# Transposing a small per-strip product on TensorE instead of by copies on ScalarE and a VectorE transpose

## What was changed

TensorE transposes the sum of the halves. VectorE's addition now writes each block of 32 columns four times side by side (`tT_sb`), TensorE turns the eight resulting blocks of 64 x 128 into one PSUM bank (`turn_t`), and ScalarE copies that bank to `t_rep` and, in four smaller copies, to `t_sb`, the weights of the last chunk. The eight spreading copies and VectorE's transpose are gone. `t_ps`, `t_rep` and `tT_sb` have one buffer instead of two, and the bank that held the second projection buffer now belongs to `turn`. `turn_t` stands in TensorE's order behind each apply, ahead of the next projection; for the first strip it stands behind the first projection.

```diff
-        tT_sb = sb("tT_sb", [P, 2, W])
-        tT_q = sb("tT_q", [P, 2, W])
-        t_rep = sb("t_rep", [P, 2, KQ, D])
+        tT_sb = sb("tT_sb", [P, KQ, QUADRANTS, Q])
+        t_rep = sb("t_rep", [P, KQ, D])
+        t_sb = sb("t_sb", [P, KB, D])
...
-        t_ps = ctx.enter_context(nc.psum_tensor("t_ps", [P, 2, 512], FP32))
-        turn1 = ctx.enter_context(nc.psum_tensor("turn1", [P, 512], FP32))
-        turn = [turn1, t_ps[:, 1, :]]
+        t_ps = ctx.enter_context(nc.psum_tensor("t_ps", [P, 512], FP32))
+        turn = ctx.enter_context(nc.psum_tensor("turn", [P, 2, 512], FP32))
...
 # ScalarE
-                        act.wait_ge(tT_made, st + 1)
-                        both = tT_sb[:, :, :].rearrange("p w n -> p (w n)")
-                        for a in range(QUADRANTS):
-                            for half in range(2):
-                                s.copy(tT_q[a * Q:(a + 1) * Q, half, :],
-                                       both[half * Q:(half + 1) * Q, a * Q:a * Q + W]).then_inc(tT_spread, 1)
+                        act.wait_ge(turn_filled, st + 1)
+                        s.copy(t_rep[:, :, :].rearrange("p k d -> p (k d)"), turn[:, 0, :]).then_inc(t_made, 1)
+                        for q in range(QUADRANTS):
+                            lo, hi = q * Q, (q + 1) * Q
+                            src = turn[lo:hi, 0, :].rearrange("p (k q d) -> p k q d", q=QUADRANTS, d=D)
+                            s.copy(t_sb[lo:hi, :, :], src[:, :, q, :]).then_inc(t_made, 1)
...
 # VectorE
-                    v.tensor_tensor(tT_sb[0:D, :, :], twice(t_ps[0:D, b, 0:W]), twice(tT_hi[0:D, :]), ALU.add)\
+                    v.tensor_tensor(tT_sb[0:D, :, :, :], four(t_ps[0:D, 0:W]), four(tT_hi[0:D, :]), ALU.add)\
                         .then_inc(tT_made, 1)
-                def turn_t(st, b):
-                    dve.wait_ge(tT_spread, (st + 1) * 2 * QUADRANTS)
-                    src = tT_q[:, :, :].rearrange("p h (k j) -> p h k j", j=Q)
-                    dst = t_rep[:, b, :, :].rearrange("p k (h d) -> p h k d", h=2)
-                    v.transpose(dst, src).then_inc(t_made, 1)
...
 # TensorE
+                def turn_t():
+                    for k in range(KQ):
+                        block_ = tT_sb[0:D, k, :, :].rearrange("p a j -> p (a j)")
+                        ins = t.transpose(turn[:, 0, k * D:(k + 1) * D], block_, ident[0:D, 0:D])
+                    ins.then_inc(turn_filled, 1)
...
+                        if k == KQ - 1 and tT_strip is not None:
+                            pe.wait_ge(tT_made, tT_strip + 1)
...
                 def apply(st, i, b, begin=False):
-                    pe.wait_ge(t_made, st + 1)
+                    pe.wait_ge(t_made, (st + 1) * T_PARTS)
                     apply_last(i, b, begin=begin)
-                    apply_rows4(i, b, begin=begin)
+                    apply_rows4(i, b, begin=begin, tT_strip=st + 1)
...
+                pe.wait_ge(tT_made, 1)
+                turn_t()
                 project(0, 1)
                 apply(0, 0, 0, begin=True)
+                turn_t()
                 with pe.Fori(1, PAIRS) as i:
                     project(i, 0)
                     apply(i * 2 - 1, i - 1, 1)
+                    turn_t()
                     project(i, 1)
                     apply(i * 2, i, 0)
+                    turn_t()
```

More of the change, by code:

```diff
@@ L35 @@
 POOL_GAMMA = CHUNKS - 2
+T_PARTS = 1 + QUADRANTS
 COPIES = [(u, a) for a in range(QUADRANTS) for u in range(QUADRANTS)]
@@ L156, in gnn_kernel @@
         tT_made = sem("tT_made")
-        tT_spread = sem("tT_spread")
+        turn_filled = sem("turn_filled")
         t_made = sem("t_made")
@@ L327, in copy_hT @@
                         act.wait_ge(hw_made, c - 1)
-                    s.copy(hT_sb[:, c % 2, :], turn[c % 2][:, :]).then_inc(hT_copied, 1)
+                    s.copy(hT_sb[:, c % 2, :], turn[:, c % 2, :]).then_inc(hT_copied, 1)
                 for n in range(CHUNKS + 3):
@@ L346, in pair @@
                         act.wait_ge(projected[b][LAST], (i + 1) * TURN)
-                        s.copy(tT_hi[0:D, :], t_ps[D:P, b, 0:W]).then_inc(tT_hi_copied, 1)
-                        act.wait_ge(tT_made, st + 1)
-                        both = tT_sb[:, :, :].rearrange("p w n -> p (w n)")
-                        for a in range(QUADRANTS):
-                            for half in range(2):
-                                s.copy(tT_q[a * Q:(a + 1) * Q, half, :],
-                                       both[half * Q:(half + 1) * Q, a * Q:a * Q + W]).then_inc(tT_spread, 1)
+                        s.copy(tT_hi[0:D, :], t_ps[D:P, 0:W]).then_inc(tT_hi_copied, 1)
+                        act.wait_ge(turn_filled, st + 1)
[4 more added lines that the diff above has]
+                            s.copy(t_sb[lo:hi, :, :], src[:, :, q, :]).then_inc(t_made, 1)
                 pair(0, True)
@@ L457, in turn_last, with add_halves, four @@
                     v.transpose(dst, moved[:, b, :]).then_inc(last_turned[b], TURN)
-                def add_halves(st, b):
+                def add_halves(st):
                     dve.wait_ge(tT_hi_copied, st + 1)
-                    def twice(t):
-                        return t.unsqueeze(1).to_broadcast([D, 2, W])
-                    v.tensor_tensor(tT_sb[0:D, :, :], twice(t_ps[0:D, b, 0:W]), twice(tT_hi[0:D, :]), ALU.add)\
+                    def four(t):
+                        return t.rearrange("p (k j) -> p k j", j=Q).unsqueeze(2).to_broadcast([D, KQ, QUADRANTS, Q])
+                    v.tensor_tensor(tT_sb[0:D, :, :, :], four(t_ps[0:D, 0:W]), four(tT_hi[0:D, :]), ALU.add)\
                         .then_inc(tT_made, 1)
-                def turn_t(st, b):
-                    dve.wait_ge(tT_spread, (st + 1) * 2 * QUADRANTS)
-                    src = tT_q[:, :, :].rearrange("p h (k j) -> p h k j", j=Q)
-                    dst = t_rep[:, b, :, :].rearrange("p k (h d) -> p h k d", h=2)
-                    v.transpose(dst, src).then_inc(t_made, 1)
                 def strip(i, b, peeled=False):
@@ L482, in strip @@
                     turn_chunk(i, b, 2)
-                    add_halves(i * 2 + b, b)
+                    add_halves(i * 2 + b)
                     turn_chunk(i, b, 3)
                     turn_last(i, b)
-                    turn_t(i * 2 + b, b)
                 for b in range(2):
@@ L537, in _ @@
                 for n in range(WARM_UP):
-                    t.transpose(t_ps[:, 0, 0:P], ident[:, :], ident[:, :])
+                    t.transpose(t_ps[:, 0:P], ident[:, :], ident[:, :])
                 def turn_h(c):
@@ L546, in turn_h @@
                         pair = hd_sb[:, c * CHUNK + 2 * j:c * CHUNK + 2 * j + 2, :].rearrange("p r d -> p (r d)")
-                        ins = t.transpose(turn[c % 2][:, j * P:(j + 1) * P], pair, ident[:, :])
+                        ins = t.transpose(turn[:, c % 2, j * P:(j + 1) * P], pair, ident[:, :])
                     ins.then_inc(h_transposed, 1)
@@ L566, in project_chunk @@
                         o = (r % 2) * D
-                        ins = t.matmul(t_ps[o:o + D, b, 0:W], e_sb[:, c * CHUNK + r, :], a_in[:, slot, r, :],
+                        ins = t.matmul(t_ps[o:o + D, 0:W], e_sb[:, c * CHUNK + r, :], a_in[:, slot, r, :],
                                        start=(c == 0 and r < 2), stop=(c == CHUNKS - 1 and r >= CHUNK - 2))
@@ L574, in project, with apply_rows4 @@
                         project_chunk(i, b, c)
-                def apply_rows4(i, b, begin=False, end=False):
+                def turn_t():
[3 more added lines that the diff above has]
+                    ins.then_inc(turn_filled, 1)
+                def apply_rows4(i, b, begin=False, end=False, tT_strip=None):
                     for g in range(ROWS4):
@@ L582, in apply_rows4 @@
                                 rows = at[a * Q:(a + 1) * Q, b, k, h, :, :].rearrange("p g n -> p (g n)")
-                                ins = t.matmul(acc[h * D:(h + 1) * D, a, :], t_rep[a * Q:(a + 1) * Q, b, (k - a) % KQ, :], rows,
+                                ins = t.matmul(acc[h * D:(h + 1) * D, a, :], t_rep[a * Q:(a + 1) * Q, k, :], rows,
                                                start=(begin and k == 0), stop=(end and k == KQ - 1))
@@ L594, in apply_last @@
                         for h in range(2):
-                            ins = t.matmul(acc[h * D:(h + 1) * D, LAST, :], t_rep[:, b, kb * QUADRANTS, :], at_last[:, b, kb, h, :],
+                            ins = t.matmul(acc[h * D:(h + 1) * D, LAST, :], t_sb[:, kb, :], at_last[:, b, kb, h, :],
                                            start=(begin and kb == 0), stop=(end and kb == KB - 1))
@@ L629, in center_y @@
                     ins.then_inc(y_centered, 1)
-                pe.wait_ge(t_made, STRIPS)
+                pe.wait_ge(t_made, STRIPS * T_PARTS)
                 pe.wait_ge(center_made, 1)
```

## What the kernel has to compute

```python
h = jnp.maximum(_layernorm(x, axis=-1), 0.0)                     # x: 5120 x 64
u = par_u[0] * par_u[1] * (diag_u[:, None] * ego_u @ W_u) + ego_u  # ego_u, ego_i: rows of h
i = par_i[0] * par_i[1] * (diag_i[:, None] * ego_i @ W_i) + ego_i
e = jnp.concatenate([u, i], axis=0)
h = adj @ (adj.T @ e)                                            # adj: 5120 x 5120, fp32
out = (h - mu) * jax.lax.rsqrt(var + LN_EPS) * ln_gamma + ln_beta + res
return x + out
```

## Baseline

| | us |
|---|---|
| median of 3 runs (lowest, highest) | 396.45 (396.02, 397.27) |
| profiled execution: its own time, span | 396.02, 394.2 |
| TensorE matmuls busy | 374.6 (95%) |
| VectorE busy | 283.7 (72%) |
| ScalarE busy | 209.5 (53%) |
| GpSimd busy | 151.0 (38%) |
| ScalarE, copies that spread the sum (160) | 64.5 |
| VectorE, transpose into the weights (20) | 13.2 |

### Profiler output for the unedited kernel

How to read it: one execution, slowest core, us unless ns; L and a number is a source line. 1 busy time by engine, 2 the same in 40 slices (tenths; PEclk the granted TensorE clock), 3 DMA queues, 4 the chain that set the end, 5 groups by cost and what they waited for, 6 DMA issues and landing times.

```text
span 394.2 us, 10664 instructions
## 1 busy us (share of the span) xinstructions
PE 374.6 (95%) x4474; PEld 199.8 (51%) x4474; DVE 283.7 (72%) x276; ACT 209.5 (53%) x410; POOL 151.0 (38%) x156
## 2 busy tenths in 40 slices
PE   6799999999999999999999999999999999999970
PEld 6676354645455463545545464545545364554350
DVE  5929998768776765877687567768776576877067
ACT  3345866655745638292644738283653829273040
POOL 3494633623614614606052341606244150624015
PEclk9899999999999999999999999999999999999996
DMA  6999999999999999899798989889898989000003
GB/s 196 354 349 346 348 350 348 348 349 348 349 348 348 348 344 335 293 309 304 251 328 288 308 297 320 291 274 320 272 319 288 313 297 312 8 0 0 2 2 133
DMA packets 106411, 107.80 MB, mean 273 GB/s; under 512 B 2720, under 2 KB 105120, under 8 KB 106400
## 3 DMA queue, kind: packets, MB, share of 16 engines
q1 hardware_dynamic: 106048, 107.62, 85.1%
q0 software_dynamic: 64, 0.00, 0.2%
q10 hardware_dynamic: 288, 0.02, 0.1%
HBM read 106.32 MB, written 1.31 MB: 273 GB/s over the span
## 4 chain that ended last, share of the span: by engine, by line
PE 85%; DVE 8%; POOL 3%; DMA 1%; issue 1%; SPq 0%; ACT 0%; DVEq 0%; POOLq 0%
PE t_ps L567 40%; PE acc L583 36%; PE acc L595 9%; POOL moved L264 2%; POOL resid L277 1%; DMA resid<-in_x_dram 1%; DVE at L452 1%; DVE a_in L512 1%; DVE at L424 1%; DVE a_in L515 1%; DVE at L412 1%; DVE var L503 1%; DVE at L417 1%; DVE at L411 0%; DVE a_in L521 0%
## 5 line engine op out<-in xcount | busy, mean ns | idle before, releaser
L452 DVE STREAM_TRANSPOSE at<-a_in 128x1024 f32<-128x1024 f32 x160 | 184.4, 1208 | 48.5 <-issue 24.4
L264 POOL TENSOR_TENSOR moved<-a_in,zero_sb 32x512 f32<-32x512 f32 x120 | 123.7, 1031 | 191.8 <-DMA a_in<-in_adj_dram 184.2
L567 PE MATMUL t_ps<-a_in,e_sb 128*64 128x256 f32 x1600 | 177.7, 380 | 0.6 <-DMA a_in<-in_adj_dram 0.6
L567 PEld LDWEIGHTS t_ps<-a_in,e_sb 128*64 128x64 f32 x1600 | 112.9, 137 | 70.6 <-issue 14.6
L583 PE MATMUL acc<-at,t_rep 32*64 32x512 f32 x2560 | 142.4, 590 | 0.0
L339 ACT COPY moved<-a_in 32x512 f32<-32x512 f32 x200 | 123.0, 615 | 15.9 <-DMA a_in<-in_adj_dram 11.0
L583 PEld LDWEIGHTS acc<-at,t_rep 32*64 32x64 f32 x2560 | 54.7, 132 | 86.4 <-issue 86.4
L352 ACT COPY tT_q<-tT_sb 32x256 f32<-32x256 f32 x160 | 64.5, 403 | 23.2 <-DVE tT_sb L465 19.7
L347 ACT COPY tT_hi<-t_ps 64x256 f32<-64x256 f32 x20 | 7.4, 368 | 103.2 <-PE t_ps L567 103.1
L457 DVE STREAM_TRANSPOSE at_last<-moved 128x2048 f32<-128x2048 f32 x20 | 45.2, 2260 | 0.0
L465 DVE TENSOR_TENSOR tT_sb<-t_ps,tT_hi 64x512 f32<-64x512 f32 x20 | 13.6, 678 | 34.5 <-ACT tT_hi L347 34.5
(11 more groups left out here) (47 smaller groups left out, 80.2 us busy)
## 6 DMA issues: line engine op xcount, KB each, us to landing
a_in<-in_adj_dram SPq DMA_DIRECT2D x100, 1024.0 KB, 8.2
resid<-in_x_dram SPq DMA_DIRECT2D x5, 256.0 KB, 5.6
out_dram<-a_in SPq DMA_DIRECT2D x5, 256.0 KB, 2.0
at<-in_L_gnn_W_u_dram SPq DMA_DIRECT2D x2, 16.0 KB, 4.9
at<-in_L_gnn_W_i_dram SPq DMA_DIRECT2D x2, 16.0 KB, 4.3
gamma_sb<-in_L_gnn_ln_gamma_dram SPq DMA_DIRECT2D x1, 32.0 KB, 7.5
beta_sb<-in_L_gnn_ln_beta_dram SPq DMA_DIRECT2D x1, 32.0 KB, 6.5
at<-in_L_gnn_diag_u_dram ACTq DMA_DIRECT2D x1, 8.0 KB, 3.0
```

Source lines behind the costliest of these rows:

```text
L264: gp.tensor_tensor(dst, src, zero, ALU.subtract).then_inc(last_moved[b], 1)
L452: v.transpose(dst, src).then_inc(turned[b][g], TURN // 2)
L567: ins = t.matmul(t_ps[o:o + D, b, 0:W], e_sb[:, c * CHUNK + r, :], a_in[:, slot, r, :], start=(c == 0 and r < 2), stop=(c == CHUNKS - 1 an ...
```

## A guess before measuring

The prediction took TensorE to bound the kernel, busy for all of a 17.55 us steady strip. It summed 396.45 + 16 (sets) + 3.6 (start) + 2.4 (end) = 418.5 us, range 411 to 426.

## Timing with the edit

Slower: a run takes 5.4% more time than it did.

The changed kernel takes 418.76 us (median of 4 runs, 418.42 to 421.67), against 396.86 us for the kernel before in the same set (396.02 to 397.85): a ratio of 1.0541, 95% interval 1.0489 to 1.0593. The ratios are estimates over the single runs and differ a little from the quotients of the medians (here 1.0552). The profiled execution took 416.86 us, its span is 415.0 us, 20.8 us more than before.

What follows compares the result with a forecast made beforehand.

Steps and rivals of the forecast that it cites:

- What bounds it: Steady strip: TensorE is busy for all 17.55 us, the other engines' work runs beside it, so added transposes lengthen the path.
- The strongest case against the forecast: Steady strips: removed port traffic had stretched TensorE's 17.55 us, winning back 0.8 us each; time near 396 us, chance 0.02 (same).
- The price of a set: Each strip's eight TensorE transposes, with the extra change of tile shape: about 0.8 us a set, 16 us for 20.
- The start: First strip: TensorE waits for the sum queued on VectorE; apply 4.4 us later, 3.6 beside the transposes already counted.
- The end: Last strip: five copies and two handovers stand exposed between the transposes and the last apply, about 2.4 us.

## Looking back

### Why the total was right and its three terms were not

**What bounds it: right.** TensorE was said to be busy for all of a steady strip, so that anything added to its order lengthens the kernel and anything taken from ScalarE and VectorE gives nothing back. The steady strip went from 17.55 to 18.19 us, and with the eight transposes added to the kernel before, every copy and VectorE's transpose left in place and nobody reading the result, it was 18.19 us as well; that kernel took 410.21 us, against 397.96 for the kernel before on the same chip. The strongest case against the forecast was that the port traffic of the removed copies and of VectorE's transpose had stretched TensorE's matmuls, so that each strip would win the price of its set back. With or without ScalarE's copies the strip is the same, so they had not. What VectorE's transpose alone did isn't shown, as the larger sum took its place (12.62 us of VectorE's work in a strip before, 12.56 after). The transposes in TensorE's order are the main cause of the slowdown from 396.86 to 418.76 us: the profiled execution became 20.8 us longer, and 12.2 of these are the 19 sets behind the applies, at 0.64 us.

**The price of a set: over-sized.** It was put at 0.8 us, 16 us for 20 sets, from transposes of 128 columns at 0.12 us. A set took 0.64 us. Made twice over, it lengthened the strip by only 0.51 us more, so a transpose of a 64 x 128 block costs 64 ns at full clock. The other 0.13 us come once a set; that the change of tile shape takes them, as the forecast assumed, is not shown. The transposes lay at the low end of the 0.06 to 0.12 us that had been taken from the rows. The Trainium skill ("TensorE: Matmul & The Clock Gate", section "LDWEIGHTS (loading the stationary operand)") sets a weight load by its columns alone, about 107 ns for 128 of them. Here a load of 128 columns and its matmul came every 64 ns, so for the pace of this stream the measurement decides.

**The start: under-sized, and the step that failed.** It was right that TensorE would stand waiting for the first sum, queued on VectorE behind three chunks. The forecast took from that a first apply 4.4 us later, with everything at its usual pace; it came 6.9 us later. Three things were missing from this term, beside 0.2 us by which this execution ran late already. The sum was costed at its old 0.64 us, but it now writes its result four times instead of twice and took 1.18 us. The first set took 1.04 us instead of the 0.8 that were allowed. And above all the clock was put at its usual pace, while the granted clock fell as TensorE stood idle for 5.07 us: 0.73 over the wait, 0.50 (1.2 GHz) for the first set, 0.85 over the projection, which took 10.16 us where it takes 8.68 at full clock. Set and projection lost 1.9 us by it. With the same wait filled by idle transposes, the clock stayed at 1.00, and set and projection took 0.64 and 8.68 us; that kernel took 417.1 us, not clear of 418.76 by the spread of the runs, so this price is read from the traces. With the sum put behind one chunk instead of three, the wait shrank to 1.75 us, the clock also held, and the kernel took 413.69 us, a ratio of 1.041 to before instead of 1.0541. The Trainium skill ("TensorE: Matmul & The Clock Gate", section "Part 1: The HAM clock gate") says that TensorE goes to half clock when it idles and comes back when it is busy again; the trace agrees, with 0.50 behind the wait and 0.98 over 42.20 to 49.68 us.

**The end: slightly over-sized.** For the copies between the last set and the last apply 2.4 us were counted; TensorE waited 1.7 us, as the four small copies take 0.26 us each and not the 0.42 us allowed.

**The sum.** In the trace, the sets behind the applies, the start and the end are 12.2 + 6.9 + 1.7 = 20.8 us. The forecast had 22.0, with the first set counted among its 16 us of sets: 15.2 + 4.4 + 2.4. So the sets and the end were put 3.7 us too high, and the start 2.5 us too low. The 418.5 us against 418.76 measured are thus near by errors that cancel, not because each term was right. Luck has a second part: the medians lie 21.9 us apart, 1.1 more than the profiled executions, as the median of the changed kernel is 1.9 us above its profiled execution (416.86 us). The runs spread up to 421.67 us, and the longest had the lowest mean clock (0.970, against 0.979 at 416.86). Where in those runs the clock was low was not recorded. Two places where an execution can lose such time were seen in other traces. When each set was made twice, the clock behind the wait for the last copies was 0.52, and the last chunk's apply took 3.50 us instead of 1.87. And in each of the four kernels that were run to test the explanation, the last part of the first projection began 1.8 to 2.1 us later than in the changed kernel's trace (31.53 to 31.86 against 29.74), behind a first stage that none of them changes.

### What to carry to other kernels

When one engine is busy for the whole of the steady loop, price a move of work by what it adds to that engine's order, and don't count what the other engines are spared: here 34 us off ScalarE bought nothing and 0.64 us a strip on TensorE cost 12 us. Look at the first and the last pass of the loop by themselves, where a result that is consumed one step sooner has no work in front of it to hide behind. When a change makes TensorE stand idle, add to the wait what the following matmuls may lose at the lower clock (here 1.9 us behind 5.07), and see whether a producer's order alone can shorten the wait.

### What the runs showed of the hardware that was not expected

A wait of 5.07 us cost TensorE a further 1.9 us through the clock, while a wait of 1.75 us in the same place, with the sum put earlier on VectorE, left it at 1.00 and cost nothing more. At the end of the kernel a wait of the same 1.67 us on the last copies left the clock at 1.00 in the changed kernel and was followed by 0.52 when each set was made twice, so the length of the wait alone doesn't say whether the clock will fall; what decides stays open. Transposes of the identity that nobody reads held the clock at 1.00 over 5.14 us, as useful matmuls do. And the sum on VectorE, with four copies of its result written instead of two, took 1215 ns instead of 678: double the elements at nearly double the time.
